# One gelu-square sum moved ahead of the first power, and the fold of the sums moved from head 11 to head 10

## What was changed

The sum that takes in the square of unit 1 is issued ahead of head 0's power. The later sums each move up by one place in the lists of heads 7 and 10, so that four stay in head 7 and two are left in head 10. DVE issues the fold at the end of head 10 instead of head 11.

```diff
-FOLD_AT, RMS_AT, RS2_AT, STAT_AT, OUT1_AT = 11, 3, 12, 14, 15
+FOLD_AT, RMS_AT, RS2_AT, STAT_AT, OUT1_AT = 10, 3, 12, 14, 15
...
-SUMS_BEFORE = {0: [("h", n) for n in range(1, UNITS)], 7: [("q", n) for n in range(1, 5)],
-               10: [("q", n) for n in range(5, 8)]}
+SUMS_BEFORE = {0: [("h", n) for n in range(1, UNITS)] + [("q", 1)], 7: [("q", n) for n in range(2, 6)],
+               10: [("q", n) for n in range(6, 8)]}
```

## What the kernel has to compute

```python
# 16 samples of 256 tokens, width 512, 16 heads of 32
scale, shift = split(emb @ W_emb + b_emb)
q, k, v = heads((rms_norm(x, g_norm) * (1 + scale) + shift) @ W_qkv)
o = softmax(rms_norm(q, g_q) @ rms_norm(k, g_k).T * 32 ** -0.5) @ v
y = o + o @ W_out
h = gelu(layer_norm(y) @ ternary(w_fc).T)            # 2048 hidden
out = x + layer_norm(h) @ ternary(w_proj).T
# layer_norm(h) needs the sum and the sum of squares of h for each token
```

## The kernel as it stood

| what | before |
|---|---|
| median of 3 runs | 1147.8 us (1147.66 to 1148.79) |
| profiled execution, its own time | 1148.41 us |
| its span | 1146.5 us |
| busy: PE, DVE, ACT, POOL | 93%, 76%, 71%, 48% |
| chain that ended last: PE, ACT, DVE | 84%, 7%, 5% |
| waits of PE's L829 for DVE's fold L1281, whole span | 4.6 us in 15 waits, longest 1.0 us |
| one iteration: sums of h on POOL end | 609.07 us |
| same iteration: first power of q and k starts, takes | 609.48 us, 2.92 us |
| same iteration: the first sum of squares takes | 1.27 us |
| same iteration: DVE uses the first power (L1245) | 613.95 us |

### Profiler output for the unedited kernel

One profiled execution on the slowest core, in us unless ns is written; L12 is line 12 of the kernel. 1 busy time (PEld: TensorE's weight loads), 2 busy tenths in 40 slices (PEclk: granted clock), 3 DMA queues, 4 the chain that ended last, 5 costly groups with the idle time before them and its releaser, 6 DMA issues.

```text
span 1146.5 us, 26244 instructions
## 1 busy us (share of the span) xinstructions
PE 1070.8 (93%) x9484; PEld 678.0 (59%) x9484; DVE 866.2 (76%) x1616; ACT 812.2 (71%) x1372; POOL 548.8 (48%) x365
## 2 busy tenths in 40 slices
PE   4647899999999999999999999999999999999796
PEld 1324565766666665766666665666666565666463
DVE  4668758788787878788787878788787878777444
ACT  4876676868768686877768586877868586776742
POOL 1522172644629083654719173553819174563425
PEclk8868999999999999999999999999999999999889
DMA  9810303121030313111030313112030312111101
GB/s 349 300 31 1 93 20 75 57 48 65 25 87 37 74 54 73 55 39 60 30 91 37 73 55 73 55 30 62 37 91 37 73 55 55 38 23 35 38 1 55
DMA packets 75501, 74.20 MB, mean 65 GB/s; under 512 B 6592, under 2 KB 56000, under 8 KB 74944
## 3 DMA queue, kind: packets, MB, share of 16 engines
q1 hardware_dynamic: 75456, 73.59, 21.6%
HBM read 39.89 MB, written 8.39 MB: 42 GB/s over the span
## 4 chain that ended last, share of the span: by engine, by line
PE 84%; ACT 7%; DVE 5%; issue 3%; DMA 0%; SPq 0%; ACTq 0%; DVEq 0%; POOL 0%
PE F L782 9%; PE F L783 9%; PE F L625 9%; PE F L627 9%; PE QB L593 3%; PE QB L594 3%; PE QB L595 3%; PE QA L593 3%; PE QA L594 3%; PE QA L595 3%; PE T L813 2%; PE SB L681 2%; PE SA L681 2%; PE PV L698 2%; PE PV L697 2%
## 5 line engine op out<-in xcount | busy, mean ns | idle before, releaser
L782 PE MATMUL F<-yT_hi,fc_t 128*128 128x256 f16 x1024 | 227.5, 274 | 0.0
L783 PE MATMUL F<-yT_lo,fc_t 128*128 128x256 f16 x1024 | 227.2, 273 | 0.0
L552 POOL TENSOR_TENSOR rqk<-ssq,half 128x16 f32<-128x16 f32 x64 | 186.9, 2921 | 80.1 <-DVE ssq L1241 80.1
L625 PE MATMUL F<-proj_t,hs 128*128 128x512 f16 x512 | 196.9, 385 | 3.8 <-DVE hs L1206 3.8
L627 PE MATMUL F<-proj_t,hs 128*128 128x512 f16 x512 | 196.4, 384 | 0.0
L520 POOL TENSOR_TENSOR acc<-acc,hg 128x512 f32<-128x512 f32 x96 | 153.2, 1596 | 8.6
L1206 DVE SCALAR_TENSOR_TENSOR hs<-hg,g_inv,hs 128x512 f16<-128x512 f32 x128 | 112.1, 876 | 58.6 <-ACT hs L922 58.4
L527 POOL TENSOR_TENSOR acc<-acc,hq 128x512 f32<-128x512 f32 x96 | 123.4, 1285 | 19.2 <-ACT hq L978 8.9
L1220 DVE TENSOR_TENSOR p_lo<-SA,p_hi 128x512 f16<-128x512 f32 x128 | 88.2, 689 | 45.2 <-ACT p_hi L938 45.0
L917 ACT ACTIVATE hg<-F,g_fc 128x512 f32<-128x512 f32 x128 | 87.3, 682 | 49.4 <-PE F L783 47.9
L520 POOL TENSOR_TENSOR acc<-hg 128x512 f32<-128x512 f32 x16 | 20.3, 1271 | 212.2 <-DVE hs L1206 162.2
(11 more groups left out here) (192 smaller groups left out, 2752.0 us busy)
## 6 DMA issues: line engine op xcount, KB each, us to landing
stk<-qkT SPq DMA_DIRECT2D x128, 128.0 KB, 2.5
xtok<-in_x SPq DMA_DIRECT2D x16, 512.0 KB, 3.4
xT_sb<-in_xT SPq DMA_DIRECT2D x16, 512.0 KB, 3.3
stk<-qkT SPq DMA_DIRECT2D x128, 64.0 KB, 2.1
xres<-in_x SPq DMA_DIRECT2D x16, 512.0 KB, 3.3
out<-xres SPq DMA_DIRECT2D x16, 512.0 KB, 2.8
stk<-in_w_emb SPq DMA_DIRECT2D x4, 512.0 KB, 4.9
fc_t<-in_w_qkv SPq DMA_DIRECT2D x2, 1024.0 KB, 11.0
```

What stands on the lines that cost most here:

```text
L552: pool.tensor_tensor(rqk[:, n % 2, :], ssq[:, n % 2, :], half[:, :], ALU.pow).then_inc(rqk_r, 1)
L625: pe.matmul(FB[t][:, :], hs[:, 0, k // 2, col:col + P], proj_t[:, k, :], start=(k == 0), stop=False)
L782: pe.matmul(dst, w, yT_hi[:, k, :], start=(k == 0), stop=False)
L783: mm = pe.matmul(dst, w, yT_lo[:, k, :], start=False, stop=(k == KT - 1))
```

## A guess before measuring

TensorE was taken to bound the kernel, stopping in the heads only at the statistics product. Some 0.25 us sooner in fifteen iterations gives 3.75 us, taken as 3.4 us: 1144.4 us, range 1142.2 to 1147.2.

## Timing with the edit

Change in run time: -0.48%.

| what | before | after |
|---|---|---|
| median of 5 runs each | 1148.35 us | 1143.33 us |
| ratio after to before | | 0.9952 (0.994 to 0.9963) |
| span of the profiled execution | 1146.5 us | 1141.2 us |
| waits of TensorE's matmuls L829 for the fold, whole span | 4.6 us in 15 | none |
| waits of their weight loads for the fold | 2.0 us in 4 | 0.3 us in 1 |

The kernel is faster by 0.48%, about 5 us. The first row is the use of bank T in head 10, from which the two traces can be laid over each other (it starts at 563.88 in the kernel before, whose row stands behind them).

The account below looks back on a forecast made before the run.

Parts of the forecast that it names:

- strongest way to the other side: Head 10: POOL later than forecast, DVE waits for the last sum ahead of p_lo, 0.5 us an iteration, about 1155 us.
- VectorE's order was forecast: DVE, heads 10 and 11: fold 564.34, p_lo 564.94, subtraction 565.55, ending 566.24, where the fold ended at 566.49.
- The later power of head 0: POOL, head 0: first power starts about 0.9 us later, ends near 613.3, before its use at 613.95; nothing else waits.
- the sooner release: Statistics product: released some 0.25 us sooner, so most of its 0.28 us of idle goes; fifteen iterations give 3.75 us.
- 0.35 us over all iterations together: Iteration's start: for what is given back there, 3.4 us was taken in place of 3.75 us.
- gain of 3.4 us: Whole kernel: 3.75 us from fifteen iterations, taken as 3.4 us for what is given back at the iteration's start.

## Afterwards

### Why the prediction was right, and where its sum was too small

**The main cause.** In the kernel before, the product of the statistics, on the engine that bounds the kernel, waited in each of 15 iterations for the fold (VectorE's addition of the two halves of the sums), which stood last in VectorE's order. The change puts the fold into the end of head 10, ahead of two short waits of VectorE for ScalarE that it fills, and in a steady iteration the product starts 0.35 us sooner: 2.40 us after the transposes of head 10 in place of 2.75 us. The product's 15 recorded waits for the fold, 4.6 us together, are gone, and the kernel took 1143.33 us in place of 1148.35 us. The Trainium skill, Perfetto Trace Analysis, Optimization Strategy, says to look for the gaps on the engine that matters, to find what ends them, and to make that start sooner; the trace agrees, with a gap of 0.27 or 0.28 us in every steady iteration and none recorded there afterwards.

**Neither half does it alone.** With the sums alone moved the kernel stayed within its uncertainty (ratio 0.9992, 0.9983 to 1.0002) and the product kept its wait of 0.28 us. With the fold alone moved it became slower (ratio 1.0028, 1.0016 to 1.0039): VectorE waited 0.47 us for POOL's last sum and passed the delay on to the subtraction and the product. A late last sum was the prediction's strongest way to the other side, at 0.5 us an iteration. With both halves of the change it didn't happen, because POOL had two sums left instead of three, which ended 0.95 us ahead of the fold. Its price was too high: with the fold alone moved the wait came as 0.47 us, and a steady iteration took 0.29 us longer.

**VectorE's order was forecast to 0.01 us.** The prediction let the fold, `p_lo` and the subtraction start at 564.34, 564.94 and 565.55 and end at 566.24, and had the product wait for the subtraction, the reader of the shared bank that it writes. The trace after, shifted by the 1.06 us between the two positions of the transposes (563.88 and 562.82), has 564.35, 564.95, 565.55 and 566.23. The release is 0.26 us sooner. With the fold between p_lo and the subtraction, where it fills no more than the wait for ScalarE after p_lo, the product came only 0.18 us sooner and the ratio was 0.9983.

**The later power of head 0 was harmless, as forecast.** The sum that now runs ahead of head 0's power puts that power off, but the power ended near 611.8 and VectorE used its result at 612.59 without a wait for it.

**What was too small: the gain of one steady iteration's product.** The prediction equated the sooner release, 0.25 us, with the sooner product. In the loop the product gained 0.35 us, because there it follows the subtraction's end by 0.05 us and had followed the fold's by 0.14 us. Outside it, in iterations 1, 2 and 14, it gained 0.22 to 0.24 us (in iteration 14 its distance from the matmul ahead went from 0.37 to 0.15 us). About 0.07 us of the 0.35 is lost again up to the next product, 0.04 us of that ahead of the first matmul of the next iteration: it starts at 576.51 before and at 575.15 after, 1.36 us apart, where the scores right behind the product (567.54 and 566.14) are 1.40 us apart. So 0.28 us is left in a period, 3.70 us in 13, by coincidence near the 0.25 us that was put in. For such losses the prediction took off 0.35 us over all iterations together, from no row; 0.07 us in each of 13 periods is 0.9 us.

**What was missed: iteration 15 and the stretch behind it.** This iteration was counted like the others with 0.25 us. It has no q and k work between the heads, TensorE comes to the product sooner, and there the old fold cost more: the last matmul ahead started at 1083.10 and the product at 1084.29, a distance of 1.19 us that became 0.02 us (1080.08 to 1080.10). The two periods up to the last product are shorter by 2.11 us, 0.87 us up to the product of iteration 15 and 1.24 us from there to that of 16. Most of the second part goes with the clock that TensorE was granted: TensorE by stretches shows 0.86 in the 25 us after iteration 15's product before, and 0.93 in the stretch that answers to it after. The window table of the kernel before, then of the kernel after (stretch, its length, busy time of PE, granted clock, DMA share, GB/s):

```profile
1085.00:1110.00 25.00, 22.20 (x163) 0.86 0.00 1
```

```profile
1081.00:1105.70 24.70, 21.88 (x170) 0.93 0.00 1
```

Behind the last transposes of that iteration some 11 matmuls of 512 columns took 0.63 us at the lower of the two levels before and 7 after, where one takes 0.38 us at the higher. With a pitch of 0.43 and 0.21 us, four fewer are worth about 0.9 us. The traces of the experiments bear on whether the change brings that. With the fold in head 10, in the kernel after and with the fold alone moved, the product of iteration 15 didn't wait, and from it to the last product TensorE was granted 0.93 and took 48.33 and 48.43 us. With the fold behind the subtraction of head 11, in the kernel before, with the sums alone moved and with TensorE's two waits swapped, it waited 1.00, 0.91 and 1.10 us, and that stretch had 0.90 and took 49.57, 50.21 and 49.51 us. With the fold between p_lo and the subtraction it waited 1.36 us, and the stretch had 0.87 and took 50.67 us. So the shorter stretch goes with the fold's place in all six executions, one of each kernel, though two with the fold in the same place differ by 0.70 us. How the wait bears on the clock stays open. In sum the forecast of a gain of 3.4 us had the right cause and missed most of the 2.1 us at the end.

### What to carry to other kernels

Where a job of one engine only has to be done by a deadline on another, look along its engine's timeline for an idle gap ahead of the deadline and put the job into it, and check that its inputs are there first: here the same move cost 0.28% with late inputs and won 0.48% with early ones. When a product waits for several things, the release after the move is that of the next one in line, here the reader of the shared bank. A steady iteration isn't all of them: the first and last ones, with less work around the same wait, are to be priced by their own rows.

### What the runs showed of the hardware that was not expected

The product starts either 0.05 to 0.06 or 0.13 to 0.15 us after the recorded end of the VectorE job that released it last, and which of the two depends on where the iteration stands in the program. In the loop (iterations 3 to 13) it was 0.13 to 0.14 us behind the fold in the kernel before (566.49 to 566.63), and 0.05 to 0.06 us behind the subtraction in the kernel after (565.17 to 565.22), with the fold alone moved (569.84 to 569.90) and with the fold in the middle (567.48 to 567.54). In iterations 1, 2 and 14, which are written out, it was the other way round: 0.05 to 0.06 us behind the fold before, and 0.14 to 0.15 us behind the subtraction after. TensorE's program waits first for the fold and then for the bank. With these two waits swapped the delay behind the fold became 0.15 us outside the loop too, and stayed at 0.14 to 0.15 us in it. So outside the loop the short delay came when the wait that ended last stood first in the program; in the loop that doesn't hold, and why stays open. The length of the idle time doesn't set it: in the loop the short delays came with idle times of none and of 0.50 us.

The power that starts while the fold runs takes longer: 3.29 us after, where a power takes 2.91 us, and the mean of all 64 went from 2921 to 3002 ns. 81 ns times 64 is 5.2 us, where POOL's busy time as a whole grew by 4.2 us. With the sums alone moved, the fold began 1.30 us after the same power (567.20 and 565.90), and the power took 2.91 us. The Trainium skill, SBUF — State Buffer, Who interferes with whom, says that a VectorE instruction with two SBUF inputs contends with a GpSimd instruction that reads SBUF, and that the order of issue decides which of them blocks. The traces agree for one order: the fold has two SBUF inputs, and it began 0.16 us ahead of the longer power (563.29 and 563.45). In the other order they show no block: with the fold alone moved it began 0.15 us behind the power (567.96 and 567.81), and the two took 0.69 and 2.91 us. The longer power cost the kernel nothing that the trace shows on TensorE's side: the normalization that uses that power waits 0.77 us for it on VectorE, in place of 0.63 us before, and the transposes that read its result follow the matmul ahead of them at 0.03 us (568.36 and 568.39).
